# Spreading the small matmul pieces over the attention units, one per unit

**Profiler page.** The page is one execution under the profiler, slowest core; times in us unless marked ns, Lnnn a source line. Parts: engine busy times, 40 slices in busy tenths (PEclk is TensorE's granted clock), DMA queues, the critical chain, the costliest instruction groups (busy, mean ns, idle before and its releaser), DMA issues. The chain is left out here.

```text
span 595.9 us, 11646 instructions
## 1 busy us (share of the span) xinstructions
PE 464.7 (78%) x3206; PEld 222.8 (37%) x3213; DVE 374.2 (63%) x1239; ACT 338.2 (57%) x464; POOL 184.4 (31%) x239
## 2 busy tenths in 40 slices
PE   4623786899989879998987998989995149999960
PEld 1412342344335324433533433433332126655540
DVE  7575474768766687865867785531153815767781
ACT  3200654758866676885775786769893224443430
POOL 3000431201363331335341226342115200344354
PEclk9766797989999999998999998779997559999995
DMA  3003121421031202113112102121003542232311
GB/s 115 18 0 104 62 64 64 147 82 51 27 101 60 90 29 79 51 39 112 59 53 70 54 27 80 70 74 36 1 1 104 197 127 56 77 95 80 89 54 35
DMA packets 28253, 40.73 MB, mean 68 GB/s; under 512 B 3176, under 2 KB 15656, under 8 KB 28208
## 3 DMA queue, kind: packets, MB, share of 16 engines
q1 hardware_dynamic: 24144, 32.03, 17.1%
q0 software_dynamic: 2816, 6.89, 3.5%
q10 hardware_dynamic: 1248, 1.29, 0.7%
HBM read 24.60 MB, written 15.57 MB: 67 GB/s over the span
## 5 line engine op out<-in xcount | busy, mean ns | idle before, releaser
L684 ACT ACTIVATE probs<-scores 128x1024 f32<-128x1024 f32 (+1 forms) x320 | 278.5, 941 | 109.5 <-PE scores L1219 108.1
L1238 PE MATMUL outputs<-probs,v_pad 128*32 128x512 f32 (+3 forms) x1536 | 165.3, 519 | 17.9 <-POOL probs L611 13.9
L1219 PE MATMUL scores<-qT,kT 64*128 64x512 f32 (+3 forms) x768 | 136.7, 417 | 26.6 <-ACT probs L684 15.2
L611 POOL TENSOR_SCALAR_AFFINE_SELECT probs<-probs 128x512 f32<-128x512 f32 x128 | 83.7, 667 | 236.7 <-ACT probs L684 236.5
L1219 PEld LDWEIGHTS scores<-qT,kT 64*128 64x128 f32 x768 | 65.6, 192 | 135.1 <-ACT probs L684 93.5
L649 POOL DMA_INDIRECT out<-oT,number_out x40 | 38.8, 969 | 72.9 <-DVE oT L1086 63.8
L1238 PEld LDWEIGHTS outputs<-probs,v_pad 128*32 128x32 f32 x1536 | 34.5, 111 | 64.5 <-issue 30.0
L980 DVE STREAM_TRANSPOSE oT<-outputs 128x512 f32<-128x512 f32 x32 | 22.5, 707 | 47.2 <-PE outputs L1238 43.9
L1289 PE MATMUL scores<-probs,oT 128*128 x80 | 45.7, 654 | 1.0 <-ACT oT L735 0.5
L583 POOL DMA_INDIRECT xs_rows<-routed,slot x32 | 33.6, 1050 | 16.4 <-DVE slot L937 7.9
L722 ACT ACTIVATE oT<-scores 128x256 f32<-128x256 f32 x40 | 15.4, 384 | 38.2 <-PE scores L1290 32.5
(11 more groups left out here) (180 smaller groups left out, 604.3 us busy)
## 6 DMA issues: line engine op xcount, KB each, us to landing
qT<-q_spill SPq DMA_DIRECT2D x128, 64.0 KB
stage<-xs_rows SPq DMA_DIRECT2D x42, 130.0 KB, 2.0
q_spill<-q_parts SPq DMA_DIRECT2D x16, 256.0 KB, 3.0
kT<-k_spill SPq DMA_DIRECT2D x64, 64.0 KB
stage<-in_uT SPq DMA_DIRECT2D x8, 256.0 KB, 5.0
k_spill<-k_parts SPq DMA_DIRECT2D x32, 64.0 KB
probs<-in_W SPq DMA_DIRECT2D x1, 2048.0 KB, 11.0
xs_rows<-zero_rows SPq DMA_DIRECT2D x1, 1300.0 KB, 12.7
```

The costliest lines, as they stand in the source:

```text
L611: nc.gpsimd.affine_select(out=pr, in_=pr, pattern=[[0, GH], [1, P]], compare_op=ALU.is_ge, fill=0.0, base=0, channel_multiplier=-1).then_i ...
L684: nc.scalar.activation(dst, S2[n % 2][:, :, 0:w], ACT.Exp, scale=float(HD) ** -0.5).then_inc(scores_read, 1)
L1219: ins = mm(S2[n % 2][:, m, at:at + w], kT[rows, g, P * i:P * i + P], qT[rows, pair, g, CH * (c + 1) - w:CH * (c + 1)], start=True, stop=Tr ...
L1238: ins = mm(O[unit["out"] % 2][32 * j:32 * j + 32, CH - w:CH], v_pad[:, i, g, :], probs[:, u % PROBS, j, at:at + w], start=unit["first"], s ...
```

**Timings so far.**

| what | value |
|---|---|
| time, median of three runs | 599.85 us (595.65 to 600.2) |
| the profiled execution's own time | 597.69 us |
| span of the profiled execution | 595.9 us |
| PE busy | 464.7 us (78%) |
| DVE busy | 374.2 us (63%) |
| ACT busy | 338.2 us (57%) |
| POOL busy | 184.4 us (31%) |

**Task.**

```python
# u: (B=4, T=1024, D=128)
def ssm(u):                       # 256 states, scanned over time
    up = einsum('btd,sd->bts', u, W_in)
    x_t = lam * x_(t-1) + (1 - lam) * up_t
    return einsum('bts,ds->btd', xs, W_out) + u * Dskip
x = layernorm(u + ssm(u))
def ffn(x):
    h = rmsnorm(x, ln1)
    q, k, v = h@Wq+bq, h@Wk+bk, h@Wv+bv        # 16 query heads, 4 kv heads, width 8
    q, k = rmsnorm(rope(q)), rmsnorm(rope(k))
    o = causal_softmax(q k^T / sqrt(8)) v
    o = o * sigmoid(o @ Wg + bg)
    x = x + o @ Wo + bo
    h2 = rmsnorm(x, ln2)
    e = argmax(h2 @ Wr + br)                   # one of 8 experts per token
    return x + expert_e(h2)
out = layernorm(x + ffn(x))
```

**Modification.** The state output z, one piece of 12 matmuls, becomes four pieces z0, z1, z2 and z, one token tile of 128 each. The first waits for both scans and for its bank, and the last signals that the bank is full; all four write the same bank, so the three partial ones are not counted as fillings. `plan` lets a unit hold at most one piece that uses a bank. The positions of the pieces are moved. VectorE, ScalarE and GpSimd have nothing to do at z0, z1 and z2.

```diff
+PARTIAL = ("z0", "z1", "z2")
-AT_C = dict(norm=0, gate=8, proj01=18, proj23=21, keep=56, rank=45, scatter0=61, scatter1=61.5, scatter2=67, scatter3=67.5)
-AT_A = dict(up0=2, up1=5, z=30, x1T=57, qkv01=61, qkv23=65, qT=88, kT=92)
-AT_A1 = dict(up0=0, up1=2, z=8, x1T=25, qkv01=28.5, qkv23=32, qT=79, kT=83)
-AT_C0 = dict(norm=3, gate=24, proj01=36, proj23=39, keep=75, rank=76, scatter0=80, scatter1=80.5, scatter2=84, scatter3=84.5)
-AT_P1 = dict(qkv01=0, qkv23=1, qT=26, kT=28)
-AT_A0 = dict(up0=30, up1=33, z=38, x1T=56, qkv01=60, qkv23=63, qT=88, kT=91)
+AT_C = dict(norm=0, gate=8, proj01=18, proj23=22, keep=57, rank=46, scatter0=61, scatter1=61.5, scatter2=67, scatter3=67.5)
+AT_A = dict(up0=2, up1=7, z0=27, z1=31.5, z2=36, z=40.5, x1T=60, qkv01=65, qkv23=70, qT=92, kT=96)
+AT_A1 = dict(up0=0, up1=4, z0=9, z1=14, z2=19, z=24, x1T=40, qkv01=45, qkv23=50, qT=80, kT=84)
+AT_C0 = dict(norm=3, gate=14, proj01=28, proj23=33, keep=66, rank=72, scatter0=79, scatter1=79.5, scatter2=83, scatter3=83.5)
+AT_P1 = dict(qkv01=0, qkv23=3, qT=24, kT=27)
+AT_A0 = dict(up0=31, up1=35, z0=40, z1=44, z2=48, z=52, x1T=66, qkv01=71, qkv23=76, qT=94, kT=97)
...
-        while u + 1 < NU and (start[u] < t or sum(n not in BANKLESS for _, n in steps[u]) >= 2
+        while u + 1 < NU and (start[u] < t or sum(n not in BANKLESS for _, n in steps[u]) >= 1
...
-    return {p: j for j, p in enumerate([p for p in pieces if p[1] not in BANKLESS])}
+    return {p: j for j, p in enumerate([p for p in pieces if p[1] not in BANKLESS + PARTIAL])}
...
-                elif name == "z":
-                    for up in UPS:
-                        read_bank(pe, L[up])
-                    free_bank(pe, L[name])
-                    for q in range(TQ):
-                        tok = slice(P * q, P * q + P)
-                        for k in range(SH):
-                            mm(m[:, tok], xs[:, c, k, tok], w_out[:, k, :], start=k == 0, stop=False)
-                        ins = mm(m[:, tok], u_sb[:, c, tok], skip_diag[:], start=False, stop=True)
-                    ins.then_inc(full, 1)
+                elif name in PARTIAL + ("z",):
+                    q = (PARTIAL + ("z",)).index(name)
+                    if q == 0:
+                        for up in UPS:
+                            read_bank(pe, L[up])
+                        free_bank(pe, place)
+                    tok = slice(P * q, P * q + P)
+                    for k in range(SH):
+                        mm(m[:, tok], xs[:, c, k, tok], w_out[:, k, :], start=k == 0, stop=False)
+                    ins = mm(m[:, tok], u_sb[:, c, tok], skip_diag[:], start=False, stop=True)
+                    if name == "z":
+                        ins.then_inc(full, 1)
```

More of the change, by code:

```diff
@@ L155 @@
 UPS = ("up0", "up1")
-PRO = [("A0", n) for n in UPS] + [("A1", n) for n in UPS] + [("A0", n) for n in ("z", "x1T", "qkv01", "qkv23", "qT", "kT")] \
-    + [("A1", "z"), ("A1", "x1T")]
+PRO = [("A0", n) for n in UPS] + [("A1", n) for n in UPS] + [("A0", n) for n in PARTIAL + ("z", "x1T", "qkv01", "qkv23", "qT", "kT")] \
+    + [("A1", n) for n in PARTIAL + ("z", "x1T")]
 EPI = [("C1", n) for n in AT_C]
 def number(pieces):
-    return {p: j for j, p in enumerate([p for p in pieces if p[1] not in BANKLESS])}
+    return {p: j for j, p in enumerate([p for p in pieces if p[1] not in BANKLESS + PARTIAL])}
 FILLS = {"before": number(PRO), "after": number(EPI), **{k: number(sum(v, [])) for k, v in PLANS.items()}}
@@ L1145, in stage_a @@
                 cc = b * NC + c
-                m, full = M[L[name][0]], misc_full[L[name][0]]
+                place = L["z" if name in PARTIAL else name]
+                m, full = M[place[0]], misc_full[place[0]]
                 if name in ("up0", "up1"):
@@ L1260, in _ @@
             for run, name in PRO:
-                if (run, name) == ("A0", "z"):
+                if (run, name) == ("A0", "z0"):
                     pe.wait_ge(w_scaled, 1)
```

**Predicted.** The prediction took TensorE's in-order stream in the attention phase as the bound. From 599.85 us it took off 11.4 us of waits and added 8 us given back, for about 596.5 us, range 588 to 606.

**Outcome.** The kernel now needs 3.3% more time.

The kernel after takes 619.14 us (616.94 to 620.17), the kernel before 599.97 us (595.65 to 600.2), both medians of four runs. The ratio is 1.033, 95% interval 1.028 to 1.039: slower by about 19 us. The prediction was 596.5 us with a range of 588 to 606.

What follows compares the result with a forecast made beforehand.

Steps and rivals of the forecast that it cites:

- What bounds the stretch: Attention phase: TensorE's in-order stream sets the time, about 100 us per 40-unit batch, 2.5 us per unit.
- About half of the exponential and mask waits go, 10 us: TensorE's waits between 100 and 390 us, 10.5 us for exponentials and 9.4 us for masks: about half saved, 10 us.
- The x1T copy's wait, 1.4 us: TensorE's wait for the x1T copy between 100 and 390 us: all 1.4 us forecast to go.
- One unit less ahead of the query transposes, 2.4 us in each of three batches: First half of each batch: second qkv projection one unit later, VectorE's rope-and-norm chain loses a unit; 7 us charged in all.
- 1 us for the second half: Second half: rope-and-norm chain comes behind routing on VectorE, with five units instead of nine; 1 us charged.
- 8 us for all that the change gives back: Total charged for later rope-and-norm chains: 7 us in the batches' first halves plus 1 us for the second half.
- The rival that the prediction named: Second half: routing, state-norm and rope collide on VectorE, transposes wait 3 us more per batch; 606 us. Slower by over 1%: 0.22.
- 2.0 us for a state output and 0.5 us for a quarter: TensorE cost: state output 12.2/6, about 2.0 us in one unit; afterwards four 0.5 us pieces in units that were empty.

**Why the prediction was wrong.**

The forecast was a small gain, 3 us; measured was a loss of 19 us. The main cause of the loss: the new plan puts TensorE's pieces too few units behind the VectorE chains that they wait for, and TensorE, which works in order, stands still with all that comes behind. Its waits for normalized keys and normalized state rose from 4.0 to 24.0 us. Most of the loss falls in the first batch. With the first batch's plan alone put back, unit for unit, the kernel took 603.8 us against 597.9 us of the kernel before on the same chip: 6 us of loss instead of 19. With one piece of the kernel before moved two units nearer to its waiter, and nothing else changed, it took 610.4 us, 12.5 us more, and its wait for the keys was 11.5 us longer.

**What bounds the stretch: right.** TensorE's stream in order sets the pace; of the 22.5 us that the profiled span grew, 15.5 are waits of that stream (39.6 us before, 55.1 us after, between 60 and 420 us) and 5.6 its longer busy time.

**"About half of the exponential and mask waits go, 10 us": half right.** The exponentials' wait halved, from 13.5 to 7.5 us over about the same work. With one piece of the kernel before moved and nothing spread, TensorE stood still for the keys as long, and that wait was still 12.3 us; so the fall is not merely a by-product of the new stalls. The masks' wait did not move, 11.4 and 11.2 us. The longest one before, 1.99 us ahead of 171.93 us, came behind two scatters that held GpSimd from 168.42 to 170.83 us, and in the kernel after the one of 1.33 us ahead of 186.78 us came behind two scatters again, from 183.22 to 185.48 us. The x1T copy's wait, 1.4 us, went as forecast.

**"One unit less ahead of the query transposes, 2.4 us in each of three batches; 1 us for the second half": right in kind, mis-sized, and the step that failed.** The forecast allowed 8 us for all that the change gives back. Measured were 23.0 us of waits: 11.8 us more for the normalized keys, 4.3 and 3.9 us for the normalized state, and 3.0 us for the key transfer. In the steady batches the first half's wait rose to 2.7 us each, less than was charged. (In the first batch the transposes did move, by one unit, and the projection ahead of them by two, which leaves the same distance.) But the second half's transposes, for which 1 us was charged in all, waited 3.9, 1.8 and 1.8 us. Rope came behind routing on VectorE there, and the transposes stood five units behind the second qkv projection, in the first batch only four, where the kernel before had ten (the forecast counted five and nine). The rival that the prediction named, a collision of these chains with 3 us per batch, was nearer to it, though its 606 us fell short too. And two waits were not seen at all: the output projection waits for the bank that the state output holds until it is normalized, 1.3 us in each of three batches, and x1T waits 3.9 us in the first batch.

**The first batch was taken for one like the others; it is not, and here the largest part was lost.** Its plan lies around a transfer of keys that landed at 97.9 us before and at 97.8 us after. Before, the whole state output was issued ahead of it, and the norm behind it on VectorE, which takes 5.4 us in the kernel after, ran in the transfer's shadow. With one piece per unit three of the four quarters come behind the transfer; TensorE waits 8.3 us for it instead of 5.3, and x1T, now one unit behind the state output, waits for the norm. This batch lost 15.7 us, the two steady ones 3.5 and 2.8. With the pieces of the first batch's first half alone put back, the batch lost 4.5 us and the kernel took 607.9 us. That run put back the transfer's wait, x1T's and the transposes' together; how much each would give alone was not tried.

**Two costs on TensorE itself were left out of the sum: the lower clock and the longer pieces.** TensorE's busy time rose by 5.6 us for the same instructions. Behind some waits it runs at 1.2 GHz for a while: eight matmuls of the weighted values took 1.93 us behind a wait of 3.92 us, and 1.07 us ahead of it. The Trainium skill, "TensorE: Matmul & The Clock Gate", section "HAM oscillation — how this bites in real kernels", describes a matmul kernel in which work behind a long enough wait for a transfer starts at half the clock. The trace agrees for this wait. The other cost is the splitting: the forecast took 2.0 us for a state output and 0.5 us for a quarter, dividing 12.2 us by six, but that stretch holds three state outputs, and the 12.2 us count overlapping matmuls twice. From its start to that of the next work, a whole one holds TensorE for 2.87 us and a quarter for 0.87 us. With the state output whole again and all else as in the change, the busy time was 467.2 us instead of 470.3, so about half of the rise goes with the splitting.

**Was it the splitting itself?** Not by the time. With the state output whole again in the unit of its last quarter, all else as in the change, the kernel took 620.5 us: TensorE was busy 3.1 us less, but its waits for exponentials and masks were 2.0 and 4.3 us longer. Nor did pushing the waiters further back mend it: with longer distances in all batches and at most one piece that uses a bank per unit, the kernel took 614.3 us. In its profiled execution (609.7 us) the waits for keys and state fell from 24.0 to 3.0 us, but the scatter slots then came out late behind rope, GpSimd stood ahead of the scatters for 4.2 us, and TensorE waited 4.0 us for the mask behind them. That this repair failed does not show that no plan with one piece per unit can be good; a better one was not looked for, nor was taking the paired pieces apart tried by itself.

**What to carry to other kernels.**

When pieces are spread over a static plan, check each piece's distance to what waits for it on the other engines, not only how full the units become: here the evener load took 6 us off the waits for exponentials, and the chains that came out late added 20 us. Read the first and last rounds' plans apart from the steady one, since work that ran there in the shadow of a transfer can be moved out of it, as in this first batch, which lost 15.7 of the 22.5 us. Where one engine carries several chains in order, giving one of them more room takes it from the next waiter, perhaps on a third engine; the Trainium skill, "Perfetto Trace Analysis", section "Optimization Strategy", advises to go from the gap to the semaphore and to what updates it, and here that had to be done twice, from TensorE over GpSimd's mask and scatter to VectorE's slots (3.98 us, 4.21 us).

**What was not expected of the hardware.**

The clock was lower behind one short wait and not behind another of the same length. In the kernel after, TensorE was idle for 2.65 us ahead of the query transposes of the first steady batch, and for 2.65 us at the same spot of the second:

```profile
230.21 0.73 PE L1223 MATMUL scores<-qT,kT 64*128 64x512 f32 x4
234.39 1.11 PE L1143 MATMUL misc<-first,qn 128*128 128x128 f32 x4 [2.65 <-DVE kn L898]
235.43 1.22 PE L1223 MATMUL scores<-qT,kT 64*128 64x512 f32 x4
...
336.96 0.65 PE L1143 MATMUL misc<-first,qn 128*128 128x128 f32 x4 [2.65 <-DVE kn L898]
337.54 0.73 PE L1223 MATMUL scores<-qT,kT 64*128 64x512 f32 x4
```

Behind the first, four scores' matmuls took 1.22 us instead of 0.73, at the level of 1.2 GHz (granted clock 0.67 in the mean of that window). Behind the second they took 0.73 us, at 2.4 GHz (1.00). So the price of one and the same wait differed from batch to batch within an execution; the wait for a mask just ahead of it was equal too (1.60 and 1.59 us), and what decides it these runs don't show.
